# A recommender tower on one core: Gram fills and transposes in twos, another order of table groups, copies moved to VectorE

### What is the reference?

```
e = stack([tbl_f[ids[:, f]] for f in range(26)], axis=1)     # (512, 26, 128)
combined = concatenate([dense[:, None, :], e], axis=1)       # (512, 27, 128)
inter = einsum('bfd,bgd->bfg', combined, combined)           # Gram matrix of each sample
z = concatenate([dense, inter[:, iu, ju]], axis=1)           # upper triangle, 351 pairs
h = concatenate([z, dense], axis=1)                          # (512, 607)
h = maximum(h @ W_top1 + b_top1, 0)                          # 512 wide
h = maximum(h @ W_top2 + b_top2, 0)                          # 256 wide
y = h @ W_top3                                               # (512, 1)
```

### What was edited?

The groups become 1, 1, 2, 2, medium, 1, 2, 2 tables (before: 1, 1, 1, 2, medium, 2, 2, 2). The second half of the low part is made after later one-hots. Gram fills stand in twos, as do transposes. VectorE takes over one evacuation (tile 1, quartet 1) and the copy-out of pass 6. Layer-1 products of tiles 0 and 2 are put around the last transposes; the moves of tile 2 are issued by two engines, five by SyncE and three by ScalarE.

```diff
+MEDIUM_AT = 6
+    groups = [[0], [1], [2, 3], [4, 5], list(MEDIUM), [7], [8, 9], [10, 11]]
+        EVACUATED_BY_DVE = [NQ + 1] + list(range(2 * NQ, TILES * NQ))
+        COPIED_BY_DVE = A_PASSES - 2
+        def wait_picked_copied(engine, n):
+            if n > COPIED_BY_DVE:
+                engine.wait_ge(picked_copied_dve, 1)
+                n -= 1
+            engine.wait_ge(picked_copied, n)
@@ SyncE
-                for b in (1, 4, 2, 3, 0, 5, 6, 7) if t < LAST else (1, 4, 0):
+                for b in ((1, 4, 2, 3, 0, 5, 6, 7), (1, 4, 2, 3, 0, 5, 6, 7), (1, 4, 0, 5, 6), (1, 4, 0))[t]:
@@ TensorE
             pick(2)
+            pick(3)
             transpose_quartet(0, 0)
-            pick(3)
             transpose_quartet(0, 1)
...
             pick(5)
+            pick(6)
             transpose_quartet(1, 0)
-            pick(6)
             transpose_quartet(1, 1)
             pick(7)
             pick_begin(8)
             pick_next(8, 0)
             pick_next(8, 1)
             transpose_quartet(1, 2)
+            transpose_quartet(1, 3)
             pick_next(8, 2)
+            pick_next(8, 3)
             gram_fill(0, 0)
-            pick_next(8, 3)
-            pick_next(8, 4)
             gram_fill(0, 1)
-            transpose_quartet(1, 3)
-            pick_next(8, 5)
-            pick_next(8, 6)
+            for c in range(4, 8):
+                pick_next(8, c)
             gram_fill(0, 2)
-            pick_next(8, 7)
+            gram_fill(0, 3)
             pick_begin(9)
-            pick_next(9, 0)
-            gram_fill(0, 3)
-            pick_next(9, 1)
-            pick_next(9, 2)
+            for c in range(0, 4):
+                pick_next(9, c)
             gram_fill(1, 0)
+            gram_fill(1, 1)
             transpose_quartet(2, 0)
-            pick_next(9, 3)
-            pick_next(9, 4)
-            gram_fill(1, 1)
-            pick_next(9, 5)
-            pick_next(9, 6)
+            for c in range(4, 8):
+                pick_next(9, c)
             gram_fill(1, 2)
+            gram_fill(1, 3)
             transpose_quartet(2, 1)
-            pick_next(9, 7)
-            gram_fill(1, 3)
             layer1_dense_of_first_two()
             transpose_quartet(2, 2)
-            for c in range(KC):
-                layer1_pairs(0, c)
+            layer1_pairs(0, 0)
+            layer1_pairs(0, 1)
             transpose_quartet(2, 3)
+            layer1_pairs(0, 2)
...
             transpose_quartet(3, 2)
+            layer1_pairs(2, 0)
+            layer1_pairs(2, 1)
             transpose_quartet(3, 3)
-            gram_fill(3, 0)
-            gram_fill(3, 1)
-            for c in range(KC):
-                layer1_pairs(2, c)
-            gram_fill(3, 2)
-            gram_fill(3, 3)
+            layer1_pairs(2, 2)
+            for k in range(FILLS):
+                gram_fill(3, k)
             layer2(2)
@@ VectorE
-            make_onehots(8)
-            make_onehots(9, 0, 2)
+            make_onehots(8, 0, 2)
+            evacuate(1, 1)
+            make_onehots(8, 2, 5)
+            copy_picked(COPIED_BY_DVE)
+            make_onehots(8, 5)
+            make_onehots(9, 0, 3)
             copy_gram(0, 0)
-            make_onehots(9, 2, 4)
             copy_gram(0, 1)
...
-            copy_gram(1, 2)
-            evacuate(2, 1)
             dve.wait_ge(weights_loaded, 16 * N_WEIGHT_DMAS)
             dve.tensor_tensor(w_dense_sb[:, 0, :], w_dense_sb[:, 0, :], w_dense_sb[:, 1, :], ALU.add)
+            copy_gram(1, 2)
             copy_gram(1, 3)
+            evacuate(2, 1)
             evacuate(2, 2)
+            evacuate(2, 3)
             relu1(0)
-            evacuate(2, 3)
@@ ScalarE
             for k in range(FILLS):
                 copy_gram(2, k)
+            act.wait_ge(gram_copied_act, FILLS * LAST)
+            act.wait_ge(gram_copied_dve, FILLS * LAST)
+            for b in (2, 3, 7):
+                move_block(nc.scalar, LAST - 1, b)
             relu1(1)
```

More of the change, by code:

```diff
@@ L20 @@
 WARM_UP = 10
-SINGLES = 3
 PICKED_SMALL = 11
 PICKED_MEDIUM = 1
+MEDIUM_AT = 6
 SMALL_CHUNKS = 8
@@ L62, in dlrm_tower @@
     assert D == P and B == 512 and NF == 27 and KP == P and KC == len(CHUNK_BLOCKS) and TILES == 4 and N1 == 4 and N2 == 2 and NQ == 4
-    MEDIUM = range(SINGLES + 2, SINGLES + 2 + PICKED_MEDIUM)
-    groups = ([[k] for k in range(SINGLES)] + [[SINGLES, SINGLES + 1], list(MEDIUM)]
-              + [[k, k + 1] for k in range(SINGLES + 2 + PICKED_MEDIUM, NP, 2)])
+    MEDIUM = range(MEDIUM_AT, MEDIUM_AT + PICKED_MEDIUM)
+    groups = [[0], [1], [2, 3], [4, 5], list(MEDIUM), [7], [8, 9], [10, 11]]
     GROUPS = len(groups)
@@ L72, in dlrm_tower @@
     A_PASSES = PASSES - 2
-    assert SINGLES == 3 and GROUPS == 8 and PICKED_SMALL % 2 == 1 and PICKED_MEDIUM in (1, 2)
+    assert sorted(k for g in groups for k in g) == list(range(NP))
     def chunks_of_table(k):
@@ L203, in dlrm_tower @@
         picked_copied = sem("picked_copied")
+        picked_copied_dve = sem("picked_copied_dve")
         dense_copied = sem("dense_copied")
@@ L230, in dlrm_tower, with wait_all_evacuated @@
         N_WEIGHT_DMAS = 4
-        ACT_EVACUATIONS = 2 * NQ
+        EVACUATED_BY_DVE = [NQ + 1] + list(range(2 * NQ, TILES * NQ))
+        COPIED_BY_DVE = A_PASSES - 2
         def wait_evacuated(engine, m):
-            if m >= ACT_EVACUATIONS:
-                engine.wait_ge(evacuated_dve, m - ACT_EVACUATIONS + 1)
+            by_dve = sum(d <= m for d in EVACUATED_BY_DVE)
+            if m in EVACUATED_BY_DVE:
+                engine.wait_ge(evacuated_dve, by_dve)
             elif m >= 0:
-                engine.wait_ge(evacuated_act, m + 1)
+                engine.wait_ge(evacuated_act, m + 1 - by_dve)
+        def wait_all_evacuated(engine, t):
+            by_dve = sum(d < NQ * (t + 1) for d in EVACUATED_BY_DVE)
+            if by_dve > 0:
+                engine.wait_ge(evacuated_dve, by_dve)
+            engine.wait_ge(evacuated_act, NQ * (t + 1) - by_dve)
+        def wait_picked_copied(engine, n):
[3 more added lines that the diff above has]
+            engine.wait_ge(picked_copied, n)
         def quartet(q):
@@ L292, in _ @@
             sp.dma_start(table[0][:, half:SMALL_CHUNKS, :], first_rows[:, half:, :]).then_inc(table_loaded[0], 16)
[L293 to L297, removed]
+            for g in range(1, GROUPS):
                 for k in groups[g]:
@@ L300, in _ @@
                 load_wanted(g)
-                if g == SINGLES:
+                if g == WANTED:
                     sp.dma_start(dense_sb[:], dense).then_inc(dense_loaded, 16)
@@ L358, in pick_begin @@
                 if p >= 2:
-                    pe.wait_ge(picked_copied, p - 1)
+                    wait_picked_copied(pe, p - 1)
                 pe.wait_ge(hi_made, hi_count(groups[g][-1]))
@@ L405, in gram_fill @@
                 if k == 0:
-                    wait_evacuated(pe, NQ * (t + 1) - 1)
-                    pe.wait_ge(picked_copied, A_PASSES if t < TILES // 2 else PASSES)
+                    wait_all_evacuated(pe, t)
+                    wait_picked_copied(pe, A_PASSES if t < TILES // 2 else PASSES)
                     pe.wait_ge(dense_copied, 1)
@@ L428, in layer1_dense_of_first_two @@
                 pe.wait_ge(dense_loaded, 16)
-                pe.wait_ge(picked_copied, PASSES - 1)
+                wait_picked_copied(pe, PASSES - 1)
                 for n in range(N1):
@@ L464, in layer2 @@
                 if m == 0:
-                    pe.wait_ge(picked_copied, PASSES)
+                    wait_picked_copied(pe, PASSES)
                 for n in range(N2):
@@ L606, in make_pass_of_one @@
                 make_low(g, 0, 0)
-                make_onehots(p, 1, 3)
+                make_onehots(p, 1, low_half(groups[g][0]))
                 make_low(g, 1, 0)
-                make_onehots(p, 3)
+                make_onehots(p, low_half(groups[g][0]))
             def make_pass_of_two(p):
@@ L616, in make_pass_of_two @@
                 make_low(g, 0, 1)
-                make_onehots(p, 2, 3)
+                make_onehots(p, 2, 4)
                 make_low(g, 1, 0)
-                make_onehots(p, 3, 4)
+                make_onehots(p, 4, 5)
                 make_low(g, 1, 1)
-                make_onehots(p, 4)
+                make_onehots(p, 5)
             def evacuate(t, q):
@@ L625, in evacuate, with copy_picked @@
                 dve.tensor_copy(*evacuation(t, q)).then_inc(evacuated_dve, 1)
+            def copy_picked(p):
+                g, samples = passes[p]
+                n, first, width = len(groups[g]), FIRST_PICK + groups[g][0], samples.stop - samples.start
+                dve.wait_ge(picked, p + 1)
+                dve.tensor_copy(feat[:, samples, first:first + n],
+                                picked_ps[p % 2][:, 0:n, 0:width].rearrange("d a s -> d s a")).then_inc(picked_copied_dve, 1)
             def copy_gram(t, k):
@@ L660, in _ @@
                     make_pass_of_two(p)
```

(51 more changed lines are left out.)

### Where does the old version spend its time?

One profiled execution on the slowest core, in us unless ns is written; L12 is line 12 of the kernel. 1 busy time (PEld: TensorE's weight loads), 2 busy tenths in 40 slices (PEclk: granted clock), 3 DMA queues, 4 the chain that ended last, 5 costly groups with the idle time before them and its releaser, 6 DMA issues.

```text
span 107.7 us, 2648 instructions
## 1 busy us (share of the span) xinstructions
PE 100.4 (93%) x1048; PEld 88.4 (82%) x1048; DVE 73.1 (68%) x153; ACT 56.2 (52%) x98; POOL 67.0 (62%) x67
## 2 busy tenths in 40 slices
PE   3999999799999999999999999896999969999992
PEld 3986767578878779989999998796999959997970
DVE  4599999999799999999765453623554555252111
ACT  5396989990899919986447423302422204240131
POOL 3477888778777777889777777777677500006000
PEclk9999999999999999999999999999999999999999
DMA  2999999999822899710121233133122310001100
GB/s 58 293 350 370 407 390 385 403 350 345 294 62 52 285 348 387 239 30 0 49 55 49 65 91 93 46 86 91 51 55 67 94 37 6 0 6 43 30 0 1
DMA packets 7950, 16.33 MB, mean 152 GB/s; under 512 B 1933, under 2 KB 3969, under 8 KB 7938
## 3 DMA queue, kind: packets, MB, share of 16 engines
q1 hardware_dynamic: 5755, 12.15, 32.0%
q0 software_dynamic: 1888, 3.69, 12.2%
q10 hardware_dynamic: 295, 0.33, 1.3%
HBM read 15.37 MB, written 0.00 MB: 143 GB/s over the span
## 4 chain that ended last, share of the span: by engine, by line
PE 84%; DVE 8%; issue 2%; DMA 2%; SPq 1%; POOL 1%; ACT 1%; DVEq 0%; POOLq 0%
PE picked_ps L351 40%; PE gram_ps L419 16%; PE picked_ps L458 9%; PE picked_ps L475 5%; PE transposed_ps L401 5%; PE gram_ps L492 4%; DVE onehot_dve L586 3%; DVE table_lo L591 3%; DMA wanted_sb<-tables_sb 2%; PE picked_ps L432 2%; PE gram_ps L458 1%; DVE feat L625 1%; PE transposed_ps L487 1%; PE picked_ps L444 1%; SPq L264 1%
## 5 line engine op out<-in xcount | busy, mean ns | idle before, releaser
L333 POOL DMA_INDIRECT rows<-tbl,ids_sb x56 | 64.3, 1148 | 19.5 <-issue 16.8
L351 PE MATMUL picked_ps<-onehot_dve,table_hi 128*128 128x512 f32 (+1 forms) x114 | 37.3, 352 | 1.2 <-DVE table_lo L591 0.9
L351 PE MATMUL picked_ps<-onehot_dve,table_lo 128*128 128x512 f32 (+1 forms) x114 | 35.5, 338 | 0.0
L586 DVE TENSOR_SCALAR onehot_dve<-wanted_sb,row_small 128x512 fp32r<-128x512 int32 (+1 forms) x63 | 32.0, 555 | 1.8 <-DMA wanted_sb<-pick_ids 1.1
L351 PEld LDWEIGHTS picked_ps<-onehot_dve,table_hi 128*128 128x128 f32 x114 | 21.6, 190 | 5.4 <-issue 1.9
L351 PEld LDWEIGHTS picked_ps<-onehot_dve,table_lo 128*128 128x128 f32 x114 | 21.4, 188 | 2.4 <-DVE table_lo L591 0.3
L757 ACT COPY tables_sb<-gram_ps 27x216 f32<-27x216 f32 x32 | 10.8, 338 | 21.4 <-PE gram_ps L419 19.0
L631 DVE COPY tables_sb<-gram_ps 27x216 f32<-27x216 f32 x32 | 12.3, 383 | 10.9 <-PE gram_ps L419 9.0
L419 PE MATMUL gram_ps<-feat 128*64 128x54 f32 x512 | 17.5, 224 | 1.7 <-DVE feat L625 1.7
L419 PEld LDWEIGHTS gram_ps<-feat 128*64 128x64 f32 x512 | 15.9, 138 | 3.5 <-DVE feat L625 2.2
L591 DVE TENSOR_TENSOR table_lo<-tables_sb,table_hi 128x512 fp32r<-128x512 f32 (+1 forms) x24 | 16.7, 694 | 0.0
(11 more groups left out here) (43 smaller groups left out, 70.7 us busy)
## 6 DMA issues: line engine op xcount, KB each, us to landing
tables_sb<-pick_tables SPq DMA_DIRECT2D x10, 512.0 KB, 5.6
wanted_sb<-pick_ids SPq DMA_DIRECT2D x4, 512.0 KB, 5.9
rows<-tbl,ids_sb POOLq DMA_INDIRECT x56, 4.8
wanted_sb<-pick_ids SPq DMA_DIRECT2D x3, 256.0 KB, 5.8
w_pairs_sb<-w_pairs SPq DMA_DIRECT2D x1, 768.0 KB, 8.4
tables_sb<-pick_tables SPq DMA_DIRECT2D x1, 640.0 KB, 8.4
tables_sb<-pick_tables SPq DMA_DIRECT2D x2, 256.0 KB, 4.1
w_dense_sb<-w_dense SPq DMA_DIRECT2D x1, 512.0 KB, 6.4
```

What stands on the lines that cost most here:

```text
L333: pool.indirect_dma_start(rows[t % (TILES - 1)][:, f, :], None, tables[f], bass.IndirectOffsetOnAxis(ap=ids_sb[:, t * NG + f:t * NG + f + ...
L351: last = nc.tensor.matmul(picked_ps[p % 2][:, a, 0:width], part[g % 2][:, a * n + c, :], onehot[:, a, 0:width], start=c == 0 and part is t ...
L586: dve.tensor_scalar(onehot_dve[m % DVE_RING][:, 0:n, 0:width], wanted[i][:, 0:n, samples], row_numbers(g)[:, c:c + 1], None, ALU.is_equal) ...
```

### How fast was the old version?

| | before |
|---|---|
| time, median of 3 runs | 109.4 us (109.33 to 109.85) |
| profiled execution | 109.51 us, span 107.7 us |
| TensorE busy (matmuls) | 100.4 us, 93% |
| VectorE busy | 73.1 us, 68% |
| ScalarE busy | 56.2 us, 52% |
| GpSimd busy | 67.0 us, 62% |
| granted TensorE clock | full speed in all slices |
| TensorE's share of the chain that ended last | 84% |

### Faster or slower?

Run time went up by 1.4%.

The changed kernel is slower: the ratio to the kernel before is 1.0143, with a 95% interval of 1.0105 to 1.0181. As the two at full clock lie 0.74 us apart, a difference from 110.7 us is good to some 0.4 us, and the sizes of the effects are read from the traces as well.

A forecast was written before the change was run, and what follows sets the result against it. The prediction took TensorE to bound the kernel, busy for 100.4 of 107.7 us. Savings of 3.1 us and costs of 2.4 us gave 109.4 − 3.1 + 2.4 = 108.7 us, between 107.2 and 110.0.

The forecast's parts named there:

- The copy: Ahead of pass 8: TensorE waits some 1.7 us for VectorE's copy-out of pass 6, queued behind five one-hots and one evacuation.
- The group order: In the picks: the new order saves only 0.1 us, as VectorE's one-hots and low parts total the same.
- strongest way to the other side: First pass of two: VectorE 1 us short of low parts, ScalarE's three issues 1.3 us each; about 110.4 us, no separate chance.
- The moves on ScalarE: Ahead of layer 2: three moves issued before the second tile's relu may make it wait 0.7 us.
- The savings: Fewer fill returns, earlier weight sum, covered evacuation waits and last-tile fills in one run: together 3.0 us saved.
- The two waits for evacuations: Gram fills waiting for the evacuated last quartets: 1.7 us in the waits, covered by layer-1 products put between.
- the 0.42 us for the weight sum: Before the dense layer: a wait of 0.42 us ends with the weight sum, now queued earlier.
- four of the eight returns from a fill: Mixed stretch: each return to picks costs about 0.18 us; four go, about 0.8 us with turns into fills.

### Why was the prediction wrong?

The prediction was 108.7 us, faster by 0.6%; measured were about 110.7 us, slower by 1.4% (ratio 1.0143). The range, 107.2 to 110.0 us, did not hold it.

**The main cause of the outcome.** The copy-out of pass 6 was put on VectorE behind five one-hots of pass 8 and an evacuation, while pass 8 itself waits for that copy, since it reuses the bank. TensorE stood still for 2.2 us. With that copy alone put back on ScalarE the kernel took 108.27 us, and with the copy left on VectorE but put ahead of the one-hots 108.63 us: either edit makes the slower kernel faster than the 109.4 us of before.

**The copy: right in mechanism, too small.** The prediction gave it 1.7 us, though its own figures (the copy done at 51.0 us, TensorE ready at 49.1) make 1.9, from a copy of 0.65 us. The copy took 1.0 us, and the wait was 2.2 us. The estimate came from an evacuation (the copy of transposed features out of PSUM), a copy of as many elements that writes `feat` in another pattern. The copy itself had not run on VectorE before, but on ScalarE the kernel before took 1.06 us for it, and 0.66 us for the like copy of pass 7, so the trace of before could have shown that its length was not that of an evacuation.

**The group order: the step that failed.** The prediction counted 0.1 us saved, because VectorE's one-hots and low parts are the same in total in either order. It cost about 1.15 us: with the order of before put back alone the kernel took 109.57 us against 111.08 us in the profiled executions, of which 0.36 us are a later first load. Without this error the forecast would have been near 110 us. The total does not decide, since VectorE can run only six one-hots ahead of TensorE. By the timelines of both engines a pass of one table takes about 4.0 us on VectorE (seven one-hots at 0.4, two low parts at 0.6) and 3.7 on TensorE, a pass of two at full width about 7.3 and 7.5, and a pass of two at half width about 5.2 and 3.7. In the new order both full passes of two come early; behind them VectorE stood idle for 1.1 us with its six buffers full (0.8 us with the order of before put back). Then a pass of one and two half passes follow in a row, each of them longer on VectorE than on TensorE, and TensorE waits: the two half passes took 4.12 and 4.15 us in place of 3.7. With the order of before put back a full pass of two stands ahead of the half passes, and it and the first half pass ran without a gap, 11.12 us for their 64 matmuls. The traces put the whole price there: where the first half pass starts, the two orders are 0.37 us apart, no more than the later first load, and where the second one ends, 1.51 us. That the lead is lost in this way is read from the traces; the run shows the price, and no run changed the number of buffers.

The prediction named another shortage as its strongest way to the other side, with 110.4 us: VectorE late in the first pass of two, and 1.3 us for each of ScalarE's issues. That wait did come (1.6 us against 0.9 before), but it is 1.3 us with the order of before put back too, and where pass 6 starts the two orders are level; the issues took 1.1 us in the mean. That 110.4 lies near the measured 110.7 us is luck.

**The moves on ScalarE: right in mechanism, too small.** The prediction gave 0.7 us, from two issues at 2.56 us. Three took 3.2 us, layer 2 of tile 1 waited 1.0 us for the relu queued behind them, and with all eight moves back on SyncE the rest of the kernel was 1.2 us shorter. The second queue bought nothing: layer 1 of tile 2 found its pairs ready with one queue as well.

**The savings: right, a little too small.** The prediction had 3.0 us for fills and transposes in twos, the earlier weight sum and the hidden evacuations. With the three costs undone at once the kernel took 106.03 us, 3.4 us less than before by the medians and 3.1 by the ratio (0.9718; its interval spans 2.3 to 3.9 us). The two waits for evacuations, the 0.42 us for the weight sum and four of the eight returns from a fill are gone from the trace. From the start of pass 8 to the dense layer that kernel took 17.7 us in place of 18.9 (0.8 us was counted there), and from there to the end of the last Gram fill 24.95 us in place of 27.5 (2.2 us was counted). No run undid one of the savings alone.

The sum by the runs: −3.4 for what remains of the change, +2.3 for the copy (mean of 2.4 and 2.1), +1.15 for the order, +1.2 for the moves, which makes +1.3 us on 109.4, or 110.7. The prediction missed by 2.0 us: 1.25 from the order, 0.6 from the copy and 0.5 from the moves, less 0.4 of savings undercounted.

### What carries over to other kernels?

Before a copy is moved to another engine, ask who waits for it, and put it ahead of everything in that engine's queue that the same waiter does not need yet; work for the pass that is blocked is the worst thing to put in front of it. Where two engines feed each other through a short ring, equal totals say nothing: compare the two engines pass by pass, and do not line up the passes in which the same one is slower. A second DMA queue is worth having only if the transfer is late with one, and the engine that issues pays for each issue with time in its own queue.

### What did the runs show of the hardware?

A DMA issue takes time in the queue of the engine that issues it. In the changed kernel the three moves of 36, 28 and 2 KB within SBUF held ScalarE's queue for 1.68, 0.84 and 0.67 us, one after the other, and ScalarE did no arithmetic meanwhile; SyncE issued its five of the same tile in 4.19 us. The long one was ScalarE's first move. For the last tile, 15 us later, ScalarE issued blocks of the same 36 and 28 KB in

```profile
98.03 1.73 ACTq L280 DMA_DIRECT2D wanted_sb<-tables_sb  x2
```

1.73 us, where the kernel before, in which they were its first moves, needed 2.56 us. So some 0.8 us of the 3.2 us belong to the first move on that engine; why it takes longer no run shows. The Trainium skill, in "DMA: Bandwidth & Descriptors", section "Anatomy of one DMA — SWDGE (gpsimd) path", calls descriptor generation small and says that many descriptors can be emitted before it shows; it speaks of DMAs issued from GpSimd. The changed kernel has three such moves, of 6, 4 and 2 KB, and they took GpSimd 1.78 us, about 0.6 us each; what part of an issue is descriptor generation no run here shows.

Copies of one size do not take one time. In the kernel before, ScalarE copied two tables at half width, 128x512 elements, from PSUM to `feat` in 1.06 and 1.04 us for passes 6 and 8 and in 0.66 and 0.60 us for passes 7 and 9; the latter write another pair of columns, from the other set of banks. VectorE took 1.0 us for the copy of pass 6 too. No run varied the columns, so the cause is open.

A wait of TensorE can cost more than its own length. In the run with all moves on SyncE, the profiled execution stood for 2.3 us ahead of pass 8 like the changed kernel, and then ran at a lower clock. The columns are stretch, length, then busy time of PE, PEld, VectorE, ScalarE and GpSimd, the granted clock, the share of DMA and GB/s:

```profile
50.50:52.90 2.40, 0.16 (x2) 0.00 (x0) 2.40 (x6) 1.84 (x3) 1.79 (x3) 1.00 0.11 27
52.90:57.20 4.30, 4.27 (x24) 4.05 (x26) 1.74 (x4) 0.87 (x2) 3.38 (x4) 0.62 0.22 60
```

A mean of 0.62 over that stretch means that most of it ran at the lower of the clock's two levels, 1.2 instead of 2.4 GHz; six transposes took 1.28 us there instead of 0.66. The profiled execution with the copy back on ScalarE did the same behind its 1.9 us wait ahead of the first pass of two: 0.62 over the next 3.73 us. The changed kernel's profiled execution kept a clock of 1.00 behind both waits, so it does not happen each time. Where it does, it costs 1.5 us or more: with the group order of before put back, the kernel took 109.50 to 109.65 us at a mean clock of 1.00 and 110.99 to 111.19 us at 0.984, with the copy back on ScalarE 108.14 to 108.37 and 109.87 to 109.93 us, and with all moves on SyncE 109.36 us at 1.00, 111.11 and 111.29 at 0.984 and 112.95 at 0.969. The Trainium skill, in "TensorE: Matmul & The Clock Gate", section "What's actually happening", says that the gate passes either half or all pulses, depending on how busy TensorE has just been, which agrees with these rows.
